# Three of layer 1's seven product blocks in three float32r passes each, the blocks at later steps, and one buffer for the diagonal blocks

## The chip, the cores and the metric

The kernel runs on one core of a Trainium2 chip. The metric is the device time of one execution in microseconds; the kernel before is given by the median of three runs. TensorE is PE in the profile, VectorE DVE, ScalarE ACT, GpSimd POOL, and SyncE, which only issues DMAs here, SP.

## The reference

A batch of 1024 rows looks up 40 fields of 16 numbers each. Three layers of a compressed interaction network follow, and a small dense network (400 to 512 to 256 to 1):

```python
e = stack([tbl_f[ids[:, f]] for f in range(40)], axis=1)     # (1024, 40, 16)
x = e
for k in (k0, k1, k2):                                        # (128, 40, 40), (128, 128, 40) twice
    x = einsum('bhd,bmd,ohm->bod', x, e, k)                   # (1024, 128, 16)
    outputs.append(sum(x, axis=-1))                           # (1024, 128)
z = concatenate(outputs, axis=1)
h = relu(concatenate([z, dense_ctx], axis=1) @ W_top1 + b_top1)
h = relu(h @ W_top2 + b_top2)
y = h @ W_top3
```

Everything is float32.

## The kernel before, in words

**Tiling.** The batch is cut into 8 tiles of 128 rows, a tile into 4 groups of 32 rows, a group into 4 chunks of 8 rows. A group has 32 x 16 = 512 columns (row and embedding position), a chunk 128. Groups are counted through in this text, from 0 to 31. Tile 0 and tile 7 are written out; tiles 1 to 6 are one loop on each engine, so that the loop jumps back ahead of groups 8, 12, 16, 20 and 24.

**Steps.** In each group every engine walks through the same 40 steps, 10 for each chunk (`in_steps`). At a step it first does what a list of others says for this step, and then its share of the bank of this step. The places in the lists (`BLOCK_AT`, `PRODUCT_AT`, `X_HIGH` and so on) are numbers of steps and the whole order is written out by hand; engines meet only through semaphores.

**Layer 2, the bulk.** The product of layer 1's result x with k1 (128 x 5120) fills 10 banks of 512 columns for each chunk. PE writes a bank in three matmuls (lines 750 to 752) on float32r operands: x and k1 are each split into a high half (a copy to float32r) and a low half (the rest), and high x high, high x low and low x high are added up. Five PSUM banks Y form a ring: the bank of step s may be written once the bank of step s - 5 has been read. The even banks are read by ACT, which scales them by the embedding (four instructions of 128 columns, line 590); POOL adds ACT's five results to one with four additions (lines 375 and 379). The odd banks belong to the chunk before; DVE reads them and folds them into that sum (four instructions of 128 columns at line 465, called a fold here), and its first fold of a chunk waits for POOL's last addition. At the start of each chunk DVE sums the sum of the chunk before last over its four parts (`sum_x2`, line 449); six steps later PE multiplies the result with that chunk's block-diagonal matrix of embeddings, eBlk (`make_G`, line 671), and ACT copies it out (`copy_G`). The bank of step 6 needs the fold of step 1, the bank of step 16 that of step 11.

**Layer 1, for the next group.** prod holds seven blocks of 120 partitions x 512 columns: embeddings loaded by DMA in shifted order (`load_shifts`) and multiplied by DVE with eRep (`product`, line 429: block 0 a group ahead at step 31, blocks 1 and 2 at step 1, 3 and 4 at step 11, 5 and 6 at step 21). PE adds them up in the bank pX1 by one float32 matmul for each block (`add_block`, line 659, at the steps of `BLOCK_AT`), which the profile shows as two instructions. Then ACT copies pX1 to xH (`x_high`, line 541), DVE makes xL (`x_low`, line 435) and sums pX1 over the embedding positions (`sum_z1`, line 441). PE's step 0 of the next group waits for xL, and its block 0 there for the sum.

**eBlk.** It has two halves, for even and odd groups. SP fills a half with eight DMAs (`load_blocks`) once ACT has copied the transposed embeddings eT of that group at step 22 of the group before. `make_G` of a group's first chunk stands at step 26 of that group and waits for the eight.

**SP's queue** in a group: store the gathered rows of the group after next, load them back in three layouts, load prod's blocks 0 to 3 for it (each waits until PE has used the block of the group before it), fill eBlk, load blocks 4 to 6.

**Layer 3** (line 683) and the dense network run beside this, spread over the steps of the following tile.

## Time and profile before

| | |
|---|---|
| median of 3 runs | 1332.68 us (1331.91 to 1334.24) |
| the profiled execution, its own time | 1336.12 us |
| its span | 1334.0 us |
| mean granted TensorE clock | 0.997 |
| PE busy | 1286.6 us (96%) |
| DVE, POOL, ACT busy | 1036.2, 995.3, 813.3 us |

Busy is the share of the span in which an engine has an instruction in work; for PE the ends of matmuls are modelled and neighbours overlap, so the distance between starts says what a matmul occupies. An instruction's idle time before it is put down to what released it.

### The profile page before, as it was taken

What the parts mean: (1) busy time and instruction counts of PE and PEld (TensorE: products, weight loads), DVE (VectorE), ACT (ScalarE), POOL (GpSimd) and SP (SyncE); (2) the same over time, 40 slices, a digit from 0 to 9 for tenths busy, and PEclk for the clock granted to TensorE, in tenths of its full rate; (3) what the DMA queues carried; (4) which work ended last, traced back from release to release, by engine and by line L of the source; (5) the groups of instructions that cost most, each with busy time, mean ns of one, the idle gap of its engine ahead of it and who ended that gap; (6) DMA issues with size and microseconds to landing.
All of it is one profiled execution on the core that took longest, in us unless ns stands there. A gap on an engine that the chain in (4) does not pass through costs nothing.

```text
span 1334.0 us, 25971 instructions
## 1 busy us (share of the span) xinstructions
PE 1286.6 (96%) x5536; PEld 974.9 (73%) x5536; DVE 1036.2 (78%) x2983; ACT 813.3 (61%) x2806; POOL 995.3 (75%) x867
## 2 busy tenths in 40 slices
PE   2899999999999999999999999999999999999998
PEld 1577777777677776777777777777767777777787
DVE  3688888877878878888787788888788787666563
ACT  2566666666666665666666666666666666655562
POOL 7889888877787887777787778788777777754441
PEclk9999999999999999999999999999999999999999
DMA  6363222222222222122122222212222221210000
GB/s 192 82 193 105 58 55 60 68 71 59 60 69 49 53 68 70 48 68 67 39 64 69 70 48 69 65 39 65 70 64 54 68 55 46 66 47 23 3 1 1
DMA packets 136351, 84.12 MB, mean 63 GB/s; under 512 B 94175, under 2 KB 104671, under 8 KB 135968
## 3 DMA queue, kind: packets, MB, share of 16 engines
q1 hardware_dynamic: 125984, 80.28, 20.9%
q0 software_dynamic: 10240, 2.64, 2.6%
q14 instruction: 108, 0.88, 0.2%
q8 instruction: 19, 0.31, 0.1%
HBM read 76.31 MB, written 3.94 MB: 60 GB/s over the span
## 4 chain that ended last, share of the span: by engine, by line
PE 86%; DVE 6%; issue 4%; POOL 2%; DMA 1%; ACT 1%; DVEq 0%; SPq 0%; ACTq 0%; POOLq 0%
PE Y L750 20%; PE Y L752 19%; PE Y L751 19%; PE pX L659 13%; PE pG L671 5%; PE pP L683 4%; DVE acc L465 4%; DVE prod L429 2%; POOL acc L379 1%; POOL rows L347 1%; PE pP L728 1%; PE pG L683 1%; ACT scaled L590 1%; PE pP L723 0%; PE pP L721 0%
## 5 line engine op out<-in xcount | busy, mean ns | idle before, releaser
L590 ACT ACTIVATE scaled<-Y,eT 128x128 f32<-128x128 f32 x2560 | 731.3, 372 | 466.7 <-PE Y L752 449.1
L465 DVE SCALAR_TENSOR_TENSOR acc<-Y,eT,acc 128x128 f32<-128x128 f32 x2560 | 702.6, 342 | 236.1 <-PE Y L752 227.7
L750 PE MATMUL Y<-k1H,xH 128*128 128x512 f32 x1280 | 635.2, 496 | 4.7 <-DVE acc L465 2.3
L379 POOL TENSOR_TENSOR acc<-acc,scaled 128x512 f32<-128x512 f32 x384 | 498.6, 1299 | 146.0 <-ACT scaled L590 135.9
L752 PE MATMUL Y<-k1H,xL 128*128 128x512 f32 x1280 | 503.1, 393 | 0.0
L751 PE MATMUL Y<-k1L,xH 128*128 128x512 f32 x1280 | 501.6, 392 | 0.0
L347 POOL DMA_INDIRECT rows<-in_table,idx x300 | 299.4, 998 | 50.1 <-issue 23.0
L750 PEld LDWEIGHTS Y<-k1H,xH 128*128 128x128 f32 x1280 | 241.6, 189 | 96.6 <-issue 47.7
L751 PEld LDWEIGHTS Y<-k1L,xH 128*128 128x128 f32 x1280 | 242.6, 190 | 86.4 <-issue 51.7
L752 PEld LDWEIGHTS Y<-k1H,xL 128*128 128x128 f32 x1280 | 240.3, 188 | 56.1
L375 POOL TENSOR_TENSOR acc<-scaled 128x512 f32<-128x512 f32 x128 | 166.4, 1300 | 106.3 <-ACT scaled L590 105.7
L659 PE MATMUL pX<-prod,w 120*128 120x512 f32 x448 | 230.4, 597 | 10.6 <-DVE prod L429 10.6
L429 DVE TENSOR_TENSOR prod<-prod,eRep 120x512 f32<-120x512 f32 x224 | 170.0, 791 | 8.6 <-DMA prod<-e 8.6
L449 DVE TENSOR_REDUCE x<-acc 128x128 f32<-128x512 f32 x128 | 138.1, 1079 | 14.5 <-issue 9.7
L683 PEld LDWEIGHTS pP<-G,k 128*128 128x128 f32 x560 | 105.4, 188 | 28.9
L659 PEld LDWEIGHTS pX<-prod,w 120*128 120x128 f32 x448 | 83.2, 190 | 34.7 <-DVE prod L429 14.6
L683 PE MATMUL pP<-G,k 128*128 (+1 forms) x560 | 107.0, 272 | 0.0
L671 PE MATMUL pG<-eBlk,x 128*128 128x328 f32 x256 | 92.0, 441 | 1.7 <-DVE x L449 1.6
L546 ACT ACTIVATE G<-pG 128x328 f32 (+1 forms) x128 | 59.1, 462 | 4.7 <-PE pG L671 4.7
L671 PEld LDWEIGHTS pG<-eBlk,x 128*128 128x128 f32 x256 | 48.2, 189 | 13.1 <-DVE x L449 2.3
L811 PE MATMUL pP<-ident 128*128 128x128 f32 x16 | 3.8, 429 | 26.4 <-DMA eRep<-e 26.4
L347 POOL DMA_INDIRECT rows<-in_table,idx_all x20 | 24.4, 1221 | 6.1 <-issue 5.8
(64 smaller groups left out, 278.4 us busy)
## 6 DMA issues: line engine op xcount, KB each, us to landing
prod<-e SPq DMA_DIRECT2D x224, 240.0 KB
eRep<-e SPq DMA_DIRECT2D x32, 240.0 KB
rows<-in_table,idx POOLq DMA_INDIRECT x300
eBlk<-eT SPq DMA_DIRECT2D x256, 10.0 KB
e<-rows SPq DMA_DIRECT2D x192, 20.0 KB
G<-in_k SPq DMA_DIRECT2D x1, 2560.0 KB, 10.8
mixed<-e SPq DMA_DIRECT2D x64, 40.0 KB
k<-in_k SPq DMA_DIRECT2D x1, 2560.0 KB, 9.5
```

The costliest lines, as they stand in the source:

```text
L347: pool.indirect_dma_start(rows[:, half, q, :], None, table, bass.IndirectOffsetOnAxis(which, 0)).then_inc(gathered[half], 16)
L375: pool.tensor_tensor(total, scaled[:, 0, :], scaled[:, 1, :], ALU.add).then_inc(add_done, 1)
L379: pool.tensor_tensor(total, total, scaled[:, i, :], ALU.add).then_inc(add_done, 1)
L429: dve.tensor_tensor(prod[:, j, :], prod[:, j, :], eRep[:, g % 2, :], ALU.mult).then_inc(prod_ready, 1)
L465: dve.scalar_tensor_tensor(total, Y[s % RING][:, q * H:(q + 1) * H], eT[:, g % 2, c, m:m + 1], total, ALU.mult, ALU.add).then_inc(stt_done, 1)
L590: o = act.activation(scaled[:, a, q * H:(q + 1) * H], Y[s % RING][:, q * H:(q + 1) * H], ACT.Copy, scale=eT[:, g % 2, c, m:m + 1])
L659: pe.matmul(pX1[:, :], w0[:, j, :], prod[:, j, :], start=j == 0, stop=j == BLOCKS - 1).then_inc(prod_used, 1)
L671: pe.matmul(pG[:, 0:GCOLS], x2[:, t % 2, :], eBlk[:, g % 2, c, :, :].rearrange("n b m -> n (b m)"), start=True, stop=True).then_inc(g_ps, 1)
L683: a = pe.matmul(bank[:, 0:TILE_B], k2[:, m, :], G[:, bass.ds(T % 2, 1), m, :].rearrange("h one b -> h (one b)"), start=m == 0, stop=m == M ...
L750: pe.matmul(y_, xH[:, half, x], k1H[:, w], start=True, stop=False)
L751: pe.matmul(y_, xH[:, half, x], k1L[:, w], start=False, stop=False)
L752: return pe.matmul(y_, xL[:, half, x], k1H[:, w], start=False, stop=True)
```

## The change

Three blocks of the seven, 2, 4 and 6, go through PE in halves as layer 2 does: ACT rounds the product to prodH (`round_product`, at steps 5, 15 and 25), DVE subtracts to get prodL (`product_rest`, at steps 9, 19 and 29, ahead of the fold that stands at the same step), and PE runs three float32r matmuls in place of the float32 one. Their weights wS are split once at the start. It holds for the groups from 2 on. PE's blocks move from steps 2, 5, 8, 15, 18, 25, 28 to 2, 8, 13, 18, 23, 28, 33. ACT's `x_high` moves from step 34 to 35, DVE's `x_low` from 36 to 37 and `sum_z1` from 38 to 39; DVE has no fold at even steps, so on DVE these two keep their place between the same folds. eBlk becomes one buffer, which SP fills for the current group when `make_G` of the last chunk of the group before (step 16) is done, between the loads of blocks 2 and 3.

```diff
--- before.py
+++ after.py
@@ -56,8 +56,15 @@
 
 AHEAD_AT = 31
 PRODUCT_AT = [None, 1, 1, 11, 11, 21, 21]
-BLOCK_AT = [2, 5, 8, 15, 18, 25, 28]
-X_HIGH, X_LOW, SUM_Z1 = 34, 36, 38
+SPLIT = (2, 4, 6)
+EARLY = 2
+ROUND_AT = [5, 15, 25]
+REST_AT = [9, 19, 29]
+BLOCK_AT = [2, 8, 13, 18, 23, 28, 33]
+X_HIGH, X_LOW, SUM_Z1 = 35, 37, 39
 
 PRODUCT_LATE = [13, 16, 19, 22, 25, 28, 31]
 BLOCK_LATE = [16, 19, 22, 25, 28, 31, 34]
@@ -119,6 +126,11 @@
         wide = sb("wide", [WIDE, B + 512], f32r)
         dense, w1d = wide[:, 0:B], wide[:, B:B + 512]
 
+        wS = sb("wS", [PR, len(SPLIT), 2, H], f32r, align=LINE)
+        prodH = sb("prodH", [PR, NG], f32r, align=LINE)
+        prodL = sb("prodL", [PR, NG], f32r, align=LINE)
         eT = sb("eT", [128, 2, CHUNKS, M])
         eRep = sb("eRep", [PR, 2, NG], align=LINE)
         prod = sb("prod", [PR, BLOCKS, NG], align=LINE)
@@ -127,7 +139,7 @@
         scaled = sb("scaled", [128, ABANKS, BANK_M * H], align=LINE)
         acc = sb("acc", [128, ACCS, BANK_M, H], align=LINE)
         x2 = sb("x2", [128, 2, H], align=LINE)
-        eBlk = sb("eBlk", [128, 2, CHUNKS, CHUNK_B, GM], align=LINE)
+        eBlk = sb("eBlk", [128, CHUNKS, CHUNK_B, GM], align=LINE)
         G = sb("G", [H, 2, GM, TILE_B], align=LINE)
         z1 = sb("z1", [H, B])
         z2 = sb("z2", [H, B])
@@ -172,6 +184,10 @@
         blk_clear = sem("blk_clear")
         prod_ready = sem("prod_ready")
         prod_used = sem("prod_used")
+        wS_high = sem("wS_high")
+        wS_ready = sem("wS_ready")
+        prod_high = sem("prod_high")
+        prod_rest = sem("prod_rest")
         xH_ready = sem("xH_ready")
         xL_ready = sem("xL_ready")
         z1_ready = sem("z1_ready")
@@ -227,6 +243,9 @@
         def is_late(T, g):
             return is_tile(T, 0) and g == 0
 
+        def is_early(T, g):
+            return is_tile(T, 0) and g < EARLY
 
 
         def fills(T, g):
@@ -291,10 +310,14 @@
             def load_blocks(T, g):
                 T, g = group_at(T, g)
                 S = T * GROUPS + g
-                sp.wait_ge(eT_ready, S + 1)
+                if due(S):
+                    sp.wait_ge(g_ps, CHUNKS * S)
+                else:
+                    sp.wait_ge(eT_ready, 1)
                 for b in range(CHUNK_B):
                     n = slice(b * D, (b + 1) * D)
-                    sp.dma_start(eBlk[n, g % 2, :, b, 0:M], eT[n, g % 2, :, :]
+                    sp.dma_start(eBlk[n, :, b, 0:M], eT[n, g % 2, :, :]
                                  ).then_inc(eBlk_in[g % 2], 16)
 
             def group(T, g, load, blocks):
@@ -302,11 +325,11 @@
                     store_rows(T, g + 2)
                     load_e(T, g + 2)
                     load_rep(T, g + 2)
-                    load_shifts(T, g + 2, 0, 4)
+                    load_shifts(T, g + 2, 0, 3)
                 if blocks:
-                    load_blocks(T, g + 1)
+                    load_blocks(T, g)
                 if load:
-                    load_shifts(T, g + 2, 4, BLOCKS)
+                    load_shifts(T, g + 2, 3, BLOCKS)
 
             def load_weights():
                 sp.dma_start(k2[:, :, :], k2_in).then_inc(tail_in, 16)
@@ -319,7 +342,7 @@
             def tile(T):
                 last = is_tile(T, TILES - 1)
                 for g in range(GROUPS):
-                    group(T, g, not last or g < GROUPS - 2, not last or g < GROUPS - 1)
+                    group(T, g, not last or g < GROUPS - 2, not is_tile(T, 0) or g > 0)
                     if is_tile(T, 0) and g == 0:
                         load_weights()
 
@@ -332,7 +355,7 @@
             load_e(0, 1)
             load_rep(0, 1)
             load_shifts(0, 1, 0, BLOCKS)
-            sp.wait_ge(blk_clear, 3)
+            sp.wait_ge(blk_clear, 2)
             load_blocks(0, 0)
             all_tiles(sp, tile)
 
@@ -407,16 +430,15 @@
 
         @block.vector
         def _(dve):
-            dve.memset(eBlk[:, :, :, :, :], 0.0).then_inc(blk_clear, 1)
+            dve.memset(eBlk[:, :, :, :], 0.0).then_inc(blk_clear, 1)
             dve.wait_ge(w0_in, 32)
             w0flat = w0[:, :, :].rearrange("p j h -> p (j h)")
             dve.tensor_tensor(w0flat, w0flat, w0b, ALU.add).then_inc(w0_ready, 1)
             dve.wait_ge(blk_clear, 1)
             dve.wait_ge(consts_in, 32)
-            for half in range(2):
-                dve.tensor_copy(eBlk[:, half, :, :, M],
-                                mask[:, None, :].to_broadcast([128, CHUNKS, CHUNK_B])
-                                ).then_inc(blk_clear, 1)
+            dve.tensor_copy(eBlk[:, :, :, M],
+                            mask[:, None, :].to_broadcast([128, CHUNKS, CHUNK_B])
+                            ).then_inc(blk_clear, 1)
             dve.wait_ge(k1_high, 1)
             dve.tensor_tensor(k1L[:, :], k1raw, k1H[:, :].bitcast(f32),
                               ALU.subtract).then_inc(k1_ready, 1)
@@ -428,6 +450,13 @@
                 dve.wait_ge(shift_in[j], 16 * (T * GROUPS + g + 1))
                 dve.tensor_tensor(prod[:, j, :], prod[:, j, :], eRep[:, g % 2, :],
                                   ALU.mult).then_inc(prod_ready, 1)
+            def product_rest(T, g, k):
+                T, g = group_at(T, g)
+                S = T * GROUPS + g
+                dve.wait_ge(prod_high, len(SPLIT) * (S - EARLY) + k + 1)
+                dve.tensor_tensor(prodL[:, :], prod[:, SPLIT[k], :], prodH[:, :].bitcast(f32),
+                                  ALU.subtract).then_inc(prod_rest, 1)
 
             def x_low(T, g):
                 T, g = group_at(T, g)
@@ -486,6 +515,9 @@
                     for j in range(0 if late else 1, BLOCKS):
                         others.append(((PRODUCT_LATE if late else PRODUCT_AT)[j],
                                        lambda j=j: product(T, g + 1, j)))
+                    if not late:
+                        for k in range(len(SPLIT)):
+                            others.append((REST_AT[k], lambda k=k: product_rest(T, g + 1, k)))
                     others.append((X_LOW_LATE if late else X_LOW, lambda: x_low(T, g + 1)))
                     others.append((SUM_Z1_LATE if late else SUM_Z1, lambda: sum_z1(T, g + 1)))
                 if nxt2:
@@ -501,6 +533,11 @@
                 product(0, 0, j)
             x_low(0, 0)
             sum_z1(0, 0)
+            dve.wait_ge(wS_high, 1)
+            for k, j in enumerate(SPLIT):
+                d = dve.tensor_tensor(wS[:, k, 1, :], w0[:, j, :], wS[:, k, 0, :].bitcast(f32),
+                                      ALU.subtract)
+            d.then_inc(wS_ready, 1)
             dve.wait_ge(wide_high, 1)
             for rows_, columns in ((slice(64, 64 + D), slice(0, B)),
                                    (slice(32, 32 + D), slice(B, B + 512))):
@@ -518,6 +555,10 @@
             act.preload_act_table(ACT.Relu)
             act.wait_ge(k1_loaded, 16)
             act.activation(k1H[:, :], k1raw, ACT.Copy).then_inc(k1_high, 1)
+            act.wait_ge(w0_ready, 1)
+            for k, j in enumerate(SPLIT):
+                a = act.activation(wS[:, k, 0, :], w0[:, j, :], ACT.Copy)
+            a.then_inc(wS_high, 1)
             act.wait_ge(wide_in, 16)
             act.activation(wide[:, :], wide_raw, ACT.Copy).then_inc(wide_high, 1)
 
@@ -539,6 +580,16 @@
                 if due(S - 1):
                     act.wait_ge(y_dve, DBANKS * CHUNKS * (S - 1))
                 act.activation(xH[:, g % 2, :], pX1[:, :], ACT.Copy).then_inc(xH_ready, 1)
+            def round_product(T, g, k):
+                T, g = group_at(T, g)
+                S = T * GROUPS + g
+                n = len(SPLIT) * (S - EARLY) + k
+                act.wait_ge(prod_ready, BLOCKS * S + SPLIT[k] + 1)
+                if due(n):
+                    act.wait_ge(prod_used, BLOCKS * (S if k else S - 1) + SPLIT[k - 1] + 1)
+                act.activation(prodH[:, :], prod[:, SPLIT[k], :], ACT.Copy).then_inc(prod_high, 1)
 
             def copy_G(K, T, t):
                 act.wait_ge(g_ps, K + 1)
@@ -609,6 +660,9 @@
                     others.append((PREP_COPY, lambda: copy_eT(T, g + 1)))
                     others.append((X_HIGH_LATE if is_late(T, g) else X_HIGH,
                                    lambda: x_high(T, g + 1)))
+                    if not is_late(T, g):
+                        for k in range(len(SPLIT)):
+                            others.append((ROUND_AT[k], lambda k=k: round_product(T, g + 1, k)))
                 if last:
                     for n, at in enumerate(DENSE_AT):
                         if min((at + 2) // GSTEPS, GROUPS - 1) == g:
@@ -656,8 +710,18 @@
                 if j == 0 and due(S):
                     pe.wait_ge(xL_ready, S)
                     pe.wait_ge(z1_ready, S)
-                pe.matmul(pX1[:, :], w0[:, j, :], prod[:, j, :], start=j == 0,
-                          stop=j == BLOCKS - 1).then_inc(prod_used, 1)
+                if j in SPLIT and not is_early(T, g):
+                    k = SPLIT.index(j)
+                    if is_tile(T, 0) and g == EARLY:
+                        pe.wait_ge(wS_ready, 1)
+                    pe.wait_ge(prod_rest, len(SPLIT) * (S - EARLY) + k + 1)
+                    pe.matmul(pX1[:, :], wS[:, k, 0, :], prodH[:, :], start=False, stop=False)
+                    pe.matmul(pX1[:, :], wS[:, k, 1, :], prodH[:, :], start=False, stop=False)
+                    pe.matmul(pX1[:, :], wS[:, k, 0, :], prodL[:, :], start=False,
+                              stop=j == BLOCKS - 1).then_inc(prod_used, 1)
+                else:
+                    pe.matmul(pX1[:, :], w0[:, j, :], prod[:, j, :], start=j == 0,
+                              stop=j == BLOCKS - 1).then_inc(prod_used, 1)
 
             def make_G(K, T, t, prepared=None):
                 g, c = divmod(t, CHUNKS)
@@ -669,7 +733,7 @@
                 if due(K):
                     pe.wait_ge(g_copied, K)
                 pe.matmul(pG[:, 0:GCOLS], x2[:, t % 2, :],
-                          eBlk[:, g % 2, c, :, :].rearrange("n b m -> n (b m)"), start=True,
+                          eBlk[:, c, :, :].rearrange("n b m -> n (b m)"), start=True,
                           stop=True).then_inc(g_ps, 1)
 
             def z3_part(T, m, bank):
```

## Rows read from the trace of the kernel before

**Rows 1.** The page's first part: busy time, share of the span, instructions.
```profile
PE 1286.6 (96%) x5536; PEld 974.9 (73%) x5536; DVE 1036.2 (78%) x2983; ACT 813.3 (61%) x2806; POOL 995.3 (75%) x867
```
**Rows 2.** Waits of PE: waiter, what released it, us in total, times, longest.
```profile
PE pX L659 <- DVE prod L429: 10.6, 8, 2.4
PE Y L750 <- DVE acc L465: 2.3, 6, 0.8
```
**Rows 3.** Timeline of PE, group 9, steps 4 to 6: start, us, instruction.
```profile
383.12 0.39 PE L752 MATMUL Y<-k1H,xL 128*128 128x512 f32 x1
383.35 1.02 PE L659 MATMUL pX<-prod,w 120*128 120x512 f32 x2
...
384.45 0.40 PE L751 MATMUL Y<-k1L,xH 128*128 128x512 f32 x1
...
384.91 0.71 PE L671 MATMUL pG<-eBlk,x 128*128 128x328 f32 x2
385.22 0.65 PE L750 MATMUL Y<-k1H,xH 128*128 128x512 f32 x1
385.70 0.40 PE L751 MATMUL Y<-k1L,xH 128*128 128x512 f32 x1
```
**Rows 4.** Timeline of DVE, group 9, from the end of group 8 to step 9.
```profile
380.27 1.06 DVE L449 TENSOR_REDUCE x<-acc 128x128 f32<-128x512 f32 x1
381.24 1.94 DVE L429 TENSOR_TENSOR prod<-prod,eRep 120x512 f32<-120x512 f32 x2
383.11 3.22 DVE L465 SCALAR_TENSOR_TENSOR acc<-Y,eT,acc 128x128 f32<-128x128 f32 x12
387.37 1.13 DVE L465 SCALAR_TENSOR_TENSOR acc<-Y,eT,acc 128x128 f32<-128x128 f32 x4 [1.05 <-PE Y L752]
389.62 1.13 DVE L465 SCALAR_TENSOR_TENSOR acc<-Y,eT,acc 128x128 f32<-128x128 f32 x4 [1.11 <-PE Y L752]
```
**Rows 5.** Timeline of POOL in the same stretch.
```profile
380.74 1.28 POOL L379 TENSOR_TENSOR acc<-acc,scaled 128x512 f32<-128x512 f32 x1
...
387.68 1.29 POOL L379 TENSOR_TENSOR acc<-acc,scaled 128x512 f32<-128x512 f32 x1 [1.40 <-ACT scaled L590]
```
**Rows 6.** Timeline of DVE, start of group 8, after a jump back.
```profile
343.14 1.05 DVE L449 TENSOR_REDUCE x<-acc 128x128 f32<-128x512 f32 x1 [1.94 <-issue]
344.10 2.35 DVE L429 TENSOR_TENSOR prod<-prod,eRep 120x512 f32<-120x512 f32 x2
346.38 4.21 DVE L465 SCALAR_TENSOR_TENSOR acc<-Y,eT,acc 128x128 f32<-128x128 f32 x16
```
**Rows 7.** Timeline of PE in group 8, steps 4 to 6.
```profile
343.39 0.39 PE L752 MATMUL Y<-k1H,xL 128*128 128x512 f32 x1
344.84 1.13 PE L659 MATMUL pX<-prod,w 120*128 120x512 f32 x2 [1.06 <-DVE prod L429]
...
347.55 0.50 PE L750 MATMUL Y<-k1H,xH 128*128 128x512 f32 x1 [0.33 <-DVE acc L465]
```
**Rows 8.** Timeline of PE, the same place in groups 12 and 24.
```profile
502.05 1.50 PE L659 MATMUL pX<-prod,w 120*128 120x512 f32 x2 [2.38 <-DVE prod L429]
...
971.92 1.13 PE L659 MATMUL pX<-prod,w 120*128 120x512 f32 x2 [2.39 <-DVE prod L429]
```
**Rows 9.** One stretch: us, busy (count) of PE, PEld, DVE, ACT, POOL, clock, DMA, GB/s.
```profile
502.70:506.00 3.30, 3.30 (x8) 2.08 (x7) 3.30 (x11) 0.00 (x0) 1.02 (x2) 0.50 0.36 37
```
**Rows 10.** Groups by line: busy us, mean ns, idle before and releasers.
```profile
L429 DVE TENSOR_TENSOR prod<-prod,eRep 120x512 f32<-120x512 f32 x224 | 170.0, 791 | 8.6 <-DMA prod<-e 8.6
L541 ACT ACTIVATE xH<-pX 128x512 fp32r<-128x512 f32 x32 | 19.8, 618 | 2.3 <-PE pX L659 2.3
```
**Rows 11.** Timeline of SP's issues, and the DMA view's time to landing.
```profile
402.00 5.22 SPq L297 DMA_DIRECT2D eBlk<-eT  x8
...
ident<-in_ident SPq DMA_DIRECT2D x1, 64.0 KB, 4.7
```
**Rows 12.** SP's longest wait: us in total, times, longest.
```profile
SPq L254 <- DMA rows<-in_table,idx: 383.7, 30, 15.6
```

## The prediction

> **What bounds the kernel now.** First the page's busy shares [rows 1]: PE has work in 96% of the span, DVE in 78%, POOL in 75%, ACT in 61%. Then PE's waits: in the steady part PE waits for DVE's products eight times (10.6 us) and for DVE's folds six times (2.3 us) [rows 2]. Then the timelines, which say what a matmul occupies: its own length counts twice where neighbours overlap, so I take distances between starts. A float32r pass of 512 columns occupies 0.23 us (383.12 to 383.35) and a bank 0.69. From the float32 block's start at 383.35 to the second pass of the next bank at 384.45 are 1.10 us, of which 0.23 is that bank's first pass: a block occupies 0.87 us. A make_G likewise: 385.70 - 384.91 - 0.23 = 0.56 us [rows 3]. So an ordinary group is as long as PE's work in it, and a microsecond off PE is a microsecond off the time until a fold comes too late for the ring. The place where that happens is step 6, whose bank needs the fold of step 1. DVE's chain ahead of that fold is long: the sum of x2, then two products, then the fold. In group 9 the fold ends at 383.11 + 1.12 (a twelve-instruction row of 3.22 us is three folds less overlap; one alone takes 1.13) = 384.23 [rows 4], and PE's bank of step 6 starts at 385.22 [rows 3]: 1.0 us to spare. After a jump back nothing is to spare: DVE loses 1.94 us to the jump, the two products take 2.35 us, the fold runs from 346.38 to about 347.50 [rows 6], and PE, which had waited 1.06 us for a product before block 1, then waits 0.33 us more and starts step 6 at 347.55 [rows 7]. Two waits in sequence, then, with the fold as the later one.
>
> **The split itself.** Three passes at 0.23 are 0.69 us in place of 0.87: 0.18 us saved. Groups 2 to 31 have three such blocks, 90 in all: 90 x 0.18 = 16.2 us. The passes here have 120 rows and the trace has no float32r pass with 120, so the bounds are 0.23 us (the passes beside it) and half the float32 block, 0.435, from the same rows, by which a block would cost 1.31 and the change lose 40 us. I take 0.23: a pass of the ordinary banks has the same 512 columns.
>
> **ACT's and DVE's added work.** ACT rounds 90 blocks at about 0.62 us, the length of x_high, which copies the same 512 columns to the same type [rows 10]: 56 us on an engine with 39% idle, placed between two banks. DVE subtracts 90 times. The nearest row is the product, also two operands in SBUF and 120 x 512, at a mean of 0.79 us [rows 10]: 71 us, which brings DVE from 1036 to about 1107 us busy, 83%. What hides it is the gap before the fold it is put ahead of: DVE is done with step 7's fold at 387.37 + 1.13 = 388.50 and waits 1.11 us for PE before step 9's [rows 4]. But POOL's addition runs then, from 387.68 to 388.97 [rows 5]. The product that starts at 381.24 while POOL adds until 382.02 shows what that does: with its successor it takes 1.94 us [rows 4, 5] where two alone would take some 1.3, so it began to move only once POOL was done. By that the subtraction runs from 388.97 to about 389.65, against 389.62 when the fold started: covered, with nothing left. The other chunks' additions are placed so that DVE would be 0 to 0.4 us late; what absorbs it is the ring, whose fold of step 11 is now later by that much and had, as step 1's, about a microsecond to spare in ordinary groups, less in the groups after a jump. I charge 1 us for all; the bounds are 0 and, if each of 90 came 0.2 us through, 18.
>
> The Trainium skill (SBUF — State Buffer, section "Who interferes with whom") says that a VectorE instruction with two SBUF inputs and a GpSimd instruction that reads SBUF exclude each other, and that the second one issued "fully blocks". Behind the row above stands just this rule, and it speaks against the change, since it adds 90 such VectorE instructions at a place where POOL adds; without it DVE's subtraction would end at 389.2 and leave 0.4 us.
>
> **The blocks' new steps.** In an ordinary group the block of step 5 leaves the stretch between the fold of step 1 and the bank of step 6. That bank's spare microsecond shrinks by 0.87 to 0.1 [rows 3, 4]. The block is paid at step 8 either way, so the move is neutral: 0. After a jump back it is not. PE is done with step 4 at 343.39 + 0.23 = 343.62, then does bank 5 and make_G (0.69 + 0.56) and stands at 344.87, to wait for the fold until 347.50: 2.6 us in one piece [rows 6, 7]. Step 6 starts no earlier than now, because the fold does not move, but block 1 was done inside today's waits and now comes after them. So the wait for the product, which the change seems to take away, is replaced by a longer one for the fold, at a price of 0.87 us. Four of the five jumps pay it in full, 3.5 us; in group 12, where a lowered clock (below) already made PE later than the fold, I take half of it, 0.4: 3.9 together. Groups 1 to 4, which also wait or nearly wait there (two of the six fold waits [rows 2] are in them), pay between 0 and 0.87 each; I take 2.2 for the four, from 0 to 3.5.
>
> **TensorE's clock.** The wait of 2.38 us in group 12 was followed by a stretch of 0.50 of the clock, the 1.2 GHz level [rows 9]; one of 2.39 us in group 24 was not, its block taking 1.13 us against 1.50 in group 12 [rows 8]. Comparing these two groups the lowered clock costs about 1.0 us where it falls partly on work that had to wait anyway. The new waits are about 2.6 us at three of the jumps and at the other two longer by 2.39 - 1.06 = 1.3 us, the difference between today's waits [rows 7, 8]: nearly 4 us. I take three dips where one was: 2 x 1.0 = 2.0 us, from 0 to 4.
>
> **SP and eBlk.** SP fills eBlk after step 16's make_G and PE needs it at step 26: ten banks and two blocks lie between, 6.9 + 0.87 + 0.69 = 8.5 us at least. The eight issues take 5.22 us, and a landing follows: at most the 4.7 us of a 64 KB load at the crowded start [rows 11], more likely about 1 for 10 KB. I take it as in time, cost 0. The loads of blocks 3 to 6 come later by the eight issues and the later steps; their products stand a full group off or nearly. SP's next task, the storing of rows, waits 12.8 us a time for POOL's gathers (383.7 / 30) [rows 12], which hides the 3 to 4 us by which SP now gets there later. ACT's x_high, one bank later, and DVE's x_low meet as before: DVE's place between folds is unchanged, cost 0, and if xH came late, some tenths of a microsecond. The smaller memset, and six short instructions for wS at the start, lie beside the wait for the first rows: 0.
>
> **The sum.** -16.2 + 1.0 + 3.9 + 2.2 + 2.0 = -7.1 us. The profiled execution took 1336.12 us for a span of 1334.0, so it would take 1329.0; it was 3.4 us above the median of the runs, and from the median 1332.68 - 7.1 = 1325.6 us. A measurement of this kernel can tell about 0.2%, 2.7 us, from no change.
>
> **The rivals.**
> *A, the forecast*: 1325.6, by its bounds 1320 to 1331. Chance 0.58.
> *B, the split pays in full*: the waits after the jumps do not grow, because the products there come earlier or the fold does, and no clock dip is added; then 16.2 us less 0 to 4 remain, about 1318. For it: ordinary groups show no other limit. Against it: at 347.55 PE waited for the fold, which no edit brings forward. Chance 0.13.
> *C, the gain is eaten at step 6*: with 0.1 us to spare there, a shift of POOL's additions costs half the 0.54 us that each of the 23 ordinary groups saves, 6 us: 1332, no change. Chance 0.12.
> *D, slower: DVE and POOL hold each other up*: each subtraction waits out an addition of 1.3 us (1.3 + 0.68 - 1.11 = 0.87 us late at the last fold), and also holds up POOL's last addition, on which the next chunk's first fold waits; that fold then misses the ring at steps 6 and 16. It decides from 0.08 us lost for each of the 90, where the 7 us are gone; at 0.2 us, 18 in place of 1, the time is 1332.7 + 10 = 1343. For it: the addition in progress in rows 5; against it: POOL has 25% idle and the fold of step 11 about a microsecond. This is the skill's rule at work (same page and section). Chance 0.11.
> *E, eBlk comes late*: with landings of 4.7 us, 9.9 against 8.5, 1.4 us in each of 31 groups, 43 us less the 7: 1369. Chance 0.03.
> *F, a pass of 120 rows isn't cheap, and the change does not do what it says*: 40 us more in place of 16 less, 1332.7 + 49 = 1382. Chance 0.03.
>
> **Range and chances.** A and B lie below 1330 but for the top of A; C is within 0.2% or just off it. The range from 1317 to 1337 leaves out the far half of B, most of D, E and F: 0.2. Faster by over 0.2%: most of A (0.55), B (0.13) and a part of C (0.05), 0.73. Within 0.2%: 0.12. Slower: D, E, F, less the mildest D, plus the sharpest C: 0.15.
>
> **What would show it.** The start distance across a split block, 0.69 us in place of 0.87, is the first thing to read; ordinary groups shorter by 0.54 us. PE's waits: none left for DVE's products after the jumps, and instead waits on folds of about 2.6 and 4 us, 16 us together, with step 6 there right behind the end of a fold. Two or three stretches of clock 0.5. Subtractions of mean 1.1 to 1.4 us, not 0.68, with POOL adding beside them, and the last fold of a chunk starting at most 0.4 us behind its bank. No wait of make_G for a DMA. I am wrong if ordinary groups don't shorten (C, D or F), if PE waits for folds at steps 6 or 16 all over the kernel (D), or if the waits after the jumps stay as short as they are (B).

## The result, and the profile after

| | before | changed |
|---|---|---|
| median | 1332.13 us (6 runs, 1330.18 to 1334.24) | 1352.51 us (6 runs, 1347.79 to 1357.10) |
| ratio | | 1.0154, 95% interval 1.0129 to 1.0179 |
| profiled execution, its span | 1336.12, 1334.0 us | 1355.27, 1353.5 us |
| mean granted TensorE clock | 0.997 | 0.987 |

The change makes the kernel 20 us slower where 7 us faster was forecast; the time lies outside the range. The page's first part of the changed kernel, beside [rows 1]:

```profile
PE 1283.3 (95%) x5626; PEld 996.9 (74%) x5626; DVE 1164.8 (86%) x3075; ACT 860.8 (64%) x2899; POOL 1021.6 (75%) x867
```

PE's busy time fell by 3 us and the span grew by 19.5 us. DVE took 129 us more, not the 71 us reckoned. The waits of PE, which answer to [rows 2]:

```profile
PE Y L814 <- DVE acc L494: 25.7, 16, 3.7
PE pG L735 <- DMA eBlk<-eT: 7.0, 1, 7.0
PE pX L723 <- DVE prod L451: 3.1, 2, 2.9
```

The waits for products (10.6 us before) are nearly gone, those for folds went from 2.3 to 25.7 us, and one wait for eBlk is new. Groups by line, beside [rows 10]:

```profile
L451 DVE TENSOR_TENSOR prod<-prod,eRep 120x512 f32<-120x512 f32 x224 | 184.0, 853 | 8.0 <-DMA prod<-e 8.0
...
L458 DVE TENSOR_TENSOR prodL<-prod,prodH 120x512 fp32r<-120x512 f32 x90 | 128.2, 1424 | 0.0
...
L592 ACT ACTIVATE prodH<-prod 120x512 fp32r<-120x512 f32 x90 | 58.1, 645 | 12.7 <-DVE prod L451 12.7
```

A subtraction takes 1.42 us on average, just above the 1.1 to 1.4 that was written down as a sign, and not one of the 90 took 0.68.

**Where it went, group by group.** The length of a group is the distance between PE's starts at its step 0 and the next one's, read from the timelines of both profiled executions (us):

| groups | before | changed | sum of differences |
|---|---|---|---|
| first start of group 0 | 38.8 | 39.3 | +0.5 |
| 0 | 36.6 | 40.1 | +3.5 |
| 1 | 36.2 | 45.7 | +9.4 |
| 2, 3, 4 | 36.5, 36.6, 38.0 | 37.8, 37.6, 38.6 | +2.8 |
| 8, 12, 16, 20, 24 | 39.4, 41.7, 39.3, 39.3, 40.7 | 42.6, 43.6, 44.9, 43.6, 42.2 | +16.6 |
| the 18 ordinary ones (5 to 7, 9 to 11, and so on; group 27: 39.8 and 39.3) | 38.96, 39.06, 38.49 | 38.39, 38.47, 38.00 | -9.9 |
| 28 to 31 | | | -1.4 |
| behind the last bank | | | -2.1 |

The ordinary groups shortened by 0.49 to 0.59 us each, as forecast (0.54). The split block can be read off PE's timeline in group 1, beside [rows 3]:

```profile
100.28 0.40 PE L718 MATMUL pX<-prodH,wS 120*128 120x512 f32 x1
100.52 0.40 PE L719 MATMUL pX<-prodH,wS 120*128 120x512 f32 x1
100.75 0.39 PE L720 MATMUL pX<-prodL,wS 120*128 120x512 f32 x1
100.98 0.40 PE L814 MATMUL Y<-k1H,xH 128*128 128x512 f32 x1
```

From 100.28 to 100.98 are 0.70 us for three passes, where one float32 block occupied 0.87. The gain is there. It is lost in groups 1 to 4, 8, 12, 16, 20 and 24, in four ways: eBlk's load, the longer wait for the fold with the clock behind it, held subtractions, and a first product held more often.

**Group 1: eBlk.** The timelines of SP and of PE:

```profile
94.75 3.11 SPq L273 DMA_DIRECT2D e<-rows  x6
...
103.34 5.30 SPq L320 DMA_DIRECT2D eBlk<-eT  x8
```
```profile
102.82 0.39 PE L816 MATMUL Y<-k1H,xL 128*128 128x512 f32 x1
110.20 1.43 PE L735 MATMUL pG<-eBlk,x 128*128 128x328 f32 x2 [6.99 <-DMA eBlk<-eT]
```

SP stands in the storing of group 3's rows until POOL has gathered them, at 94.75, though eBlk was free from step 16 on (94.15). It works through its queue and reaches eBlk at 103.34. PE wanted it at 103. The make_G behind the wait takes 1.43 us, not 0.71: the clock is down. Its stretches around the wait (columns as in [rows 9]):

```profile
100.00:103.00 3.00, 3.00 (x14) 2.27 (x13) 2.96 (x7) 2.01 (x9) 2.82 (x3) 1.00 0.39 97
...
110.50:115.00 4.50, 4.50 (x11) 2.97 (x10) 0.77 (x3) 1.47 (x5) 0.77 (x1) 0.50 0.32 104
```

**Group 8: the wait for the fold.** The timelines of DVE, of POOL and of PE after the jump, in this order, beside [rows 6, 7]:

```profile
357.56 1.06 DVE L478 TENSOR_REDUCE x<-acc 128x128 f32<-128x512 f32 x1 [2.07 <-issue]
358.55 3.59 DVE L451 TENSOR_TENSOR prod<-prod,eRep 120x512 f32<-120x512 f32 x2
362.06 4.29 DVE L494 SCALAR_TENSOR_TENSOR acc<-Y,eT,acc 128x128 f32<-128x128 f32 x16
```
```profile
358.62 1.29 POOL L398 TENSOR_TENSOR acc<-scaled 128x512 f32<-128x512 f32 x1
359.99 1.60 POOL L402 TENSOR_TENSOR acc<-acc,scaled 128x512 f32<-128x512 f32 x1
```
```profile
358.79 0.71 PE L735 MATMUL pG<-eBlk,x 128*128 128x328 f32 x2
363.23 0.50 PE L814 MATMUL Y<-k1H,xH 128*128 128x512 f32 x1 [3.72 <-DVE acc L494]
...
364.90 1.91 PE L723 MATMUL pX<-prod,w 120*128 120x512 f32 x2
```

The first wait, for block 1's product, is gone; PE runs on through make_G and stops for 3.72 us. The two products took 3.59 us, not 2.35: the first alone took 1.92 us in place of 0.68, with POOL's addition recorded beside it. And the block behind the wait takes 1.91 us in place of 1.02: the granted clock fell, as it did behind this wait in all five groups behind a jump.

**Group 12: a held subtraction.** The timelines of DVE and of POOL from step 19 on:

```profile
534.16 2.29 DVE L458 TENSOR_TENSOR prodL<-prod,prodH 120x512 fp32r<-120x512 f32 x1
536.37 1.11 DVE L494 SCALAR_TENSOR_TENSOR acc<-Y,eT,acc 128x128 f32<-128x128 f32 x4
537.52 1.07 DVE L478 TENSOR_REDUCE x<-acc 128x128 f32<-128x512 f32 x1
538.51 2.38 DVE L451 TENSOR_TENSOR prod<-prod,eRep 120x512 f32<-120x512 f32 x2
540.82 4.31 DVE L494 SCALAR_TENSOR_TENSOR acc<-Y,eT,acc 128x128 f32<-128x128 f32 x16
```
```profile
534.60 3.00 POOL L402 TENSOR_TENSOR acc<-acc,scaled 128x512 f32<-128x512 f32 x2
```

The subtraction lasts 2.29 us and pushes the next products into another pair of additions; the fold of step 21 starts at 540.82, and PE's step 26 starts 2.2 us behind its step 25, of which 0.81 us are recorded as a wait. In groups 2, 3, 4, 12, 16, 20 and 24 this distance is 2.2 to 2.5 us; `nosub` below shows 1.0 without subtractions, and groups shorter by 1.1 to 1.3 us.

### The profile page after: what moved, and what is told of

Read it like the earlier page. It is cut to its first block, busy times and chain, and to the rows that moved or that the text cites. A ratio compares the mean times of both kernels' runs of the same rounds, so it can differ in the third digit from the quotient of the medians.

```text
span 1353.5 us, 26683 instructions
## 1 busy us (share of the span) xinstructions
PE 1283.3 (95%) x5626; PEld 996.9 (74%) x5626; DVE 1164.8 (86%) x3075; ACT 860.8 (64%) x2899; POOL 1021.6 (75%) x867
## 4 chain that ended last, share of the span: by engine, by line
PE 82%; DVE 6%; issue 4%; POOL 3%; DMA 2%; SPq 1%; ACT 1%; DVEq 0%; POOLq 0%; ACTq 0%
PE Y L814 20%; PE Y L816 19%; PE Y L815 19%; PE pX L723 7%; PE pP L747 4%; PE pG L735 4%; DVE prod L451 3%; DVE acc L494 3%; POOL acc L402 2%; PE pX L718 1%; PE pX L719 1%; PE pX L720 1%; POOL rows L370 1%; ACT scaled L641 1%; PE pP L792 1%
## 5 line engine op out<-in xcount | busy, mean ns | idle before, releaser
L814 PE MATMUL Y<-k1H,xH 128*128 128x512 f32 x1280 | 598.5, 468 | 28.1 <-DVE acc L494 25.7
L370 POOL DMA_INDIRECT rows<-in_table,idx x300 | 319.9, 1066 | 50.0 <-issue 24.1
L451 DVE TENSOR_TENSOR prod<-prod,eRep 120x512 f32<-120x512 f32 x224 | 184.0, 853 | 8.0 <-DMA prod<-e 8.0
L478 DVE TENSOR_REDUCE x<-acc 128x128 f32<-128x512 f32 x128 | 138.0, 1078 | 15.2 <-issue 10.4
L723 PE MATMUL pX<-prod,w 120*128 120x512 f32 x268 | 142.4, 614 | 3.2 <-DVE prod L451 3.1
L458 DVE TENSOR_TENSOR prodL<-prod,prodH 120x512 fp32r<-120x512 f32 x90 | 128.2, 1424 | 0.0
L592 ACT ACTIVATE prodH<-prod 120x512 fp32r<-120x512 f32 x90 | 58.1, 645 | 12.7 <-DVE prod L451 12.7
L723 PEld LDWEIGHTS pX<-prod,w 120*128 120x128 f32 x268 | 51.9, 197 | 18.5 <-DVE prod L451 6.6
## 6 DMA issues: line engine op xcount, KB each, us to landing
G<-in_k SPq DMA_DIRECT2D x1, 2560.0 KB, 11.4
k<-in_k SPq DMA_DIRECT2D x1, 2560.0 KB, 11.4
```

The costliest lines, as they stand in the source:

```text
L370: pool.indirect_dma_start(rows[:, half, q, :], None, table, bass.IndirectOffsetOnAxis(which, 0)).then_inc(gathered[half], 16)
L451: dve.tensor_tensor(prod[:, j, :], prod[:, j, :], eRep[:, g % 2, :], ALU.mult).then_inc(prod_ready, 1)
L723: pe.matmul(pX1[:, :], w0[:, j, :], prod[:, j, :], start=j == 0, stop=j == BLOCKS - 1).then_inc(prod_used, 1)
L814: pe.matmul(y_, xH[:, half, x], k1H[:, w], start=True, stop=False)
```

## The experiments

Two theories went in. **Theory 1**: the split pays, and the loss is in separate places: eBlk's load in group 1, the long wait for the fold after each jump with the clock it lowers, and held-up subtractions in a few groups. **Theory 2**: DVE's subtractions, held up by POOL's additions, are what makes the folds late, and through them everything else. Each ratio is against the kernel before on the same chip, whose median was 1334.63 us beside pos_only, nosub, blkfirst and prodlate, 1335.29 us beside block5, both, best and late_nosplit, and 1334.94 us beside warm. The ratio is that of the mean times with the profiled execution left out, so it differs a little from the quotient of the medians. Beside the changed kernel it was 1332.13 us, 2.5 to 3.2 us less. So where an experiment's median is set against the changed kernel's 1352.51 us below, its gain is some 3 us larger by the ratios.

**pos_only**, the steps alone, on the kernel before:

```diff
-BLOCK_AT = [2, 5, 8, 15, 18, 25, 28]
-X_HIGH, X_LOW, SUM_Z1 = 34, 36, 38
+BLOCK_AT = [2, 8, 13, 18, 23, 28, 33]
+X_HIGH, X_LOW, SUM_Z1 = 35, 37, 39
...
-                    load_shifts(T, g + 2, 0, 4)
+                    load_shifts(T, g + 2, 0, 3)
...
-                    load_shifts(T, g + 2, 4, BLOCKS)
+                    load_shifts(T, g + 2, 3, BLOCKS)
```


> The kernel before with only the steps moved: PE's blocks at 2, 8, 13, 18, 23, 28, 33, x_high, x_low and sum_z1 a step later, prod's block 3 loaded behind eBlk; two eBlk buffers, no split. Theory 1 (the loss after the jumps comes from block 1, which now stands behind the long wait for the fold, and from the clock that this wait lowers): ordinary groups unchanged at 38.5 to 39.1 us, groups 8, 12, 16, 20 and 24 longer by 2 to 4 us each, group 1 without its 7 us wait for a DMA; about 1332 + 14 = 1346 us. Theory 2 (VectorE's subtractions, which share a port with GpSimd, are what makes the folds late): no loss, 1332 us, within 2.

Measured: 1346.25 us (1343.52 to 1350.55), ratio 1.0078 (1.0048 to 1.0108). PE's first wait there:

```profile
PE Y L750 <- DVE acc L465: 17.6, 9, 3.6
```

Ordinary groups 38.89, 39.00 and 38.43 us, the five behind a jump 44.3, 44.2, 41.8, 40.1 and 43.9, group 1 at 36.5. The new steps, with block 3 loaded behind eBlk, lose 12 us with no subtraction in the kernel. Theory 2 fails as the whole story.

**nosub**, the changed kernel without the subtractions. prodL is written once, from other numbers, so the result lacks the low part of three blocks:

```diff
-                        for k in range(len(SPLIT)):
-                            others.append((REST_AT[k], lambda k=k: product_rest(T, g + 1, k)))
+                        pass
...
+            dve.tensor_tensor(prodL[:, :], w0flat[:, 0:512], w0flat[:, 256:768],
+                              ALU.subtract).then_inc(prod_rest, 1)
...
-                    pe.wait_ge(prod_rest, len(SPLIT) * (S - EARLY) + k + 1)
+                        pe.wait_ge(prod_rest, 1)
+                    pe.wait_ge(prod_high, len(SPLIT) * (S - EARLY) + k + 1)
```


> The changed kernel without VectorE's 90 subtractions: prodL is written once at the start and PE multiplies that, so the low part of three blocks is left out of the result; PE waits for ACT's rounding instead. Theory 1: the waits behind the jumps and in group 1 stay, only the 1.1 us waits of step 26 in groups 2, 3, 4, 12, 16, 20 and 24 go, 1352 - 8 = 1344 us. Theory 2: the folds are in time again, the waits behind the jumps shrink to 2.6 us without a lowered clock, about 1325 us.

Measured: 1342.11 us (1337.20 to 1348.95), ratio 1.0073 (1.0044 to 1.0102); 10 us less than the changed kernel. The profiled execution is the fastest of the five. The distance from step 25 to 26 in groups 2, 3, 4, 12, 16, 20 and 24 is back from 2.2 to 2.5 us to about 1.0: the waits at step 26 are the subtractions'. The groups 2, 3 and 4 are shorter for it by 1.3, 1.3 and 1.2 us, group 12 by 1.1. The waits after the jumps and in group 1 stay. Two groups show the price of the steps by itself: in 8 and 20 the first product was not held (0.68 us) and the clock stayed up, though PE waited 2.5 us (timeline of PE, group 8):

```profile
352.09 0.75 PE L737 MATMUL pG<-eBlk,x 128*128 128x328 f32 x2
355.32 0.50 PE L816 MATMUL Y<-k1H,xH 128*128 128x512 f32 x1 [2.48 <-DVE acc L494]
```

They are 39.69 and 39.65 us long against 39.38 and 39.31 before: +0.3, the 0.87 for block 1 less the 0.54 of the split.

**blkfirst**, one edit in SP's queue on the changed kernel:

```diff
             def group(T, g, load, blocks):
+                if is_tile(T, 0) and g == 1:
+                    load_blocks(T, g)
+                    blocks = False
                 if load:
```


> The changed kernel with one edit in SP's queue: in group 1 the eight loads of eBlk stand ahead of the storing of rows, which waits for GpSimd's gathers until 94.8 us. Theory 1: PE's wait of 7.0 us for eBlk in group 1 goes, and with it the lowered clock behind it; group 1 shrinks from 45.6 to about 36 us, 1352.5 - 9.5 = 1343 us. Theory 2 says nothing else than 1352: the wait would be replaced by the next one.

Measured: 1346.39 us (1344.83 to 1347.50), ratio 1.0089 (1.0060 to 1.0118). Group 1 fell from 45.65 to 36.09 us, as expected. The profiled executions differ by 10.4 us (1355.27 and 1344.83), the medians by 6.1, and by the ratios (1.0154 and 1.0089) it is 8.7 us where 9.5 were expected. In the profiled execution group 24 is 2.2 us longer than in the changed kernel (44.4), its first product being held now, and group 12 shorter by 2.7 (40.9), with no lowered clock: what happens behind a jump differs from execution to execution by 2 to 3 us a group. So I take eBlk's price from group 1, not from the medians. SP's timeline shows the load where it should be:

```profile
93.18 5.65 SPq L320 DMA_DIRECT2D eBlk<-eT  x8
98.87 3.11 SPq L273 DMA_DIRECT2D e<-rows  x6
```

**prodlate**, the products of blocks 1 and 2 behind the first fold:

```diff
-PRODUCT_AT = [None, 1, 1, 11, 11, 21, 21]
+PRODUCT_AT = [None, 3, 5, 11, 11, 21, 21]
...
-ROUND_AT = [5, 15, 25]
+ROUND_AT = [7, 15, 25]
```


> The changed kernel with VectorE's products of blocks 1 and 2 moved from step 1, ahead of the chunk's first fold, to steps 3 and 5, behind it, and ACT's rounding of block 2 from step 5 to 7. Theory 1: the first fold after a jump ends 3.6 us earlier relative to the sum, PE waits under 1 us at step 6 of groups 8 to 24 and its clock stays up there; minus 3 to 4 us in each of five groups and about 1 in groups 2 to 4: 1352 - 18 = 1334 us. Theory 2: the contention only moves by a step, 1350 us.

Measured: 1332.75 us (1331.04 to 1335.73), ratio 0.9984 (0.9966 to 1.0001). The fold of step 1 ends 5.9 us after PE's step 0 of group 8 (352.56), not 9.35; the five groups are 39.2 us each and none has a lowered clock. Here 20 us went with three numbers. New in it: 2.8 us in place of 1.0 between steps 15 and 16 of these groups and of 2 to 4, for the fold of step 11 now stands behind two products that take 2.37 us, where they took 1.28 in the changed kernel (DVE's timeline, group 8):

```profile
357.37 1.12 DVE L494 SCALAR_TENSOR_TENSOR acc<-Y,eT,acc 128x128 f32<-128x128 f32 x4
...
365.74 2.37 DVE L451 TENSOR_TENSOR prod<-prod,eRep 120x512 f32<-120x512 f32 x2
```

**block5**, block 1 back where it was:

```diff
-BLOCK_AT = [2, 8, 13, 18, 23, 28, 33]
+BLOCK_AT = [2, 5, 13, 18, 23, 28, 33]
```


> The changed kernel with PE's block 1 back at step 5 instead of 8. Theory 1: after a jump the wait is cut in two by 0.87 us of work, as in the kernel before, so the five groups save 0.9 us each and one or two of the lowered clocks; ordinary groups unchanged: 1352 - 7 = 1345 us. Theory 2 (the held-up products alone make these groups long, wherever block 1 stands): 1352 us.

Measured: 1348.98 us (1347.85 to 1351.28), ratio 1.0107 (1.0086 to 1.0127). The groups behind a jump are 41.7, 41.7, 40.4, 42.6 and 41.7 us, 8.9 us less together, and the clock fell in one of the five, not in all. Step 6 starts no earlier in group 8 (9.41 us after step 0, as in the changed kernel). My expectation of unchanged ordinary groups missed: groups 6, 10, 14 and so on came to 39.3 us, 0.9 more each, and in group 10 PE waits 0.60 us for the fold at step 16, where the changed kernel has no such wait. That takes back 5 of the 8.9 us; the profiled spans differ by 4.0.

**both**, blkfirst's and prodlate's edits together:

> The edits of blkfirst and prodlate together on the changed kernel. Theory 1 (eBlk's late load in group 1 and the products ahead of the chunk's first fold are two separate losses): they add up; from prodlate's 1332.8 the 10 us of group 1 go (46.2 to about 36), 1323 us. Theory 2 (one hides behind the other): 1330 us.

Measured: 1324.95 us (1323.82 to 1326.32), ratio 0.9927 (0.9906 to 0.9947). Group 1 at 36.7 us, the five at 39.2. It is 7.8 us less than prodlate, where 10 were expected and theory 2 allowed 3: the two losses add up but for a rest of 2 us.

**best**, as both (the lines are set against both), with each chunk's products behind its first fold:

```diff
-PRODUCT_AT = [None, 3, 5, 11, 11, 21, 21]
+PRODUCT_AT = [None, 3, 5, 13, 15, 23, 25]
...
-ROUND_AT = [7, 15, 25]
+ROUND_AT = [7, 17, 27]
```


> As both, with the products of blocks 3 to 6 also moved behind the chunk's first fold (steps 13, 15, 23, 25) and the rounding of blocks 4 and 6 to steps 17 and 27. Theory 1: the 1.8 us that PE waited at step 16 in groups 2, 3, 4, 8, 12, 16, 20 and 24 of prodlate goes, 8 x 1.8 = 14 us, as that wait is for the fold of step 11 behind two held-up products; 1310 us. Theory 2 (contention with GpSimd only moves): within 3 us of both.

Measured: 1313.33 us (1312.77 to 1314.15), ratio 0.9841 (0.9825 to 0.9857): faster than both kernels. PE's waits and the page's first part:

```profile
PE pX L726 <- DVE prod L454: 3.0, 2, 2.8
PE Y L817 <- DVE acc L497: 1.8, 6, 0.8
```
```profile
PE 1273.2 (97%) x5626; PEld 989.1 (75%) x5626; DVE 1160.9 (88%) x3075; ACT 861.0 (66%) x2899; POOL 1053.8 (80%) x867
```

The waits for folds are down from 25.7 to 1.8 us, with DVE as long at work as in the changed kernel, 1160.9 us and 1164.8. What DVE's time went to did change: a subtraction takes 0.91 us on average in place of 1.42, a product 1.06 in place of 0.85. The products still meet POOL's additions, but no longer ahead of the first fold. The groups behind a jump are 37.6 to 37.9 us.

**late_nosplit**, pos_only with PRODUCT_AT = [None, 3, 5, 13, 15, 23, 25]:

> pos_only (no split, two eBlk buffers, the new steps of PE's blocks) with the products at steps 3, 5, 13, 15, 23 and 25. Theory 1: the waits after the jumps go here too, 1346 - 14 - 5 (what the kernel before waits itself) = 1326 us, and the split is worth the difference of some 16 us to best. Theory 2: 1340 us or more, as the lost time belongs to PE's block steps and not to the products'.

Measured: 1326.82 us (1326.13 to 1327.23), ratio 0.9942 (0.9923 to 0.9961). So on the steps of pos_only the products' places are worth 19 us (1346.3 to 1326.8); both moves together are worth 8 on the kernel before. The split, with its one eBlk buffer, brings another 13.5 us (1326.8 to 1313.3), 2.7 less than the 16.2 reckoned. What the products' places do without the new steps was not run.

**warm**, the changed kernel with PE kept at work in the wait:

```diff
+            def keep_warm(T):
+                pe.wait_ge(z3_ready, T - 1)
+                for _ in range(10):
+                    pe.matmul(pP[:, :], k1H[:, 0:H], k1H[:, 0:512], start=True, stop=True)
...
+                if not zero and not last and g == 0:
+                    others.append((MAKE_G, lambda: keep_warm(T)))
```


> The changed kernel with ten float32r matmuls of 512 columns (2.3 us) that nobody reads, into the free bank pP, at step 6 of groups 4, 8, 12, 16, 20 and 24, between make_G and the bank that waits for the fold. The wait for the fold is 2.6 or 3.8 us long after a jump, so they fit in it. If the lowered clock behind these waits costs what I read from the trace (1.7, 1.6, 2.9, 1.6 and 1.4 us in groups 8 to 24), it stays up, those groups shrink by that and the time falls by 9 us, to 1343 us, with the fold's end unmoved. If the clock is only a companion of late folds, the time stays at 1352 us or rises; in group 4, where the wait is under 1 us, the ten cost about 1.5 us either way.

Measured: 1345.31 us (1343.25 to 1346.15), ratio 1.0088 (1.0068 to 1.0108), 7.2 us less than the changed kernel for adding 60 matmuls. Timeline of PE in group 8:

```profile
357.43 2.73 PE L804 MATMUL pP<-k1H 128*128 128x512 f32 x10
361.38 0.51 PE L819 MATMUL Y<-k1H,xH 128*128 128x512 f32 x1 [1.23 <-DVE acc L494]
...
362.86 1.02 PE L723 MATMUL pX<-prod,w 120*128 120x512 f32 x2
```

Step 6 comes no earlier (9.44 us after step 0, against 9.41), and the block behind it takes 1.02 us, not 1.91. The clock fell behind none of the five jumps; the groups are 41.0, 40.8, 42.1, 40.8 and 42.1 us, 10.2 us less together, and group 4 is 1.8 longer.

## Why the prediction was wrong, step by step

**The split: right.** 0.70 us for 0.87, and 0.49 to 0.59 us off each ordinary group against 0.54.

**The block's new step: right in mechanism, and in size after a jump.** "The wait for the product ... is replaced by a longer one for the fold, at a price of 0.87 us": nosub's groups 8 and 20 show +0.31 and +0.34 where 0.87 - 0.54 = 0.33 follows. In groups 1 to 4 it was half of what I took: pos_only's four are together 1.0 us longer than before, and I had 2.2.

**"I take it as in time, cost 0" (eBlk): the step that failed first, 9.6 us.** The 8.5 us at least between the steps and the 5.22 us of issues held for a steady group: in group 9 SP issues from 412.23 to 417.44, and step 26 starts at 422.17 without a wait. What was left out is where SP stands when step 16 comes. I counted its wait for POOL's gathers only as cover for a later start; in group 1 that wait lasts until 94.75 and puts the load behind it. [rows 12] named the wait, and the text read it as free time. blkfirst shows it: 45.65 to 36.09 us. Rival E had the right resource with the wrong mechanism (slow landings in each of 31 groups).

**The clock: right in kind, 2.0 us more taken and about 8 more found.** I reckoned three dips of 1.0 us where one was. There was one in each of the five groups behind jumps, that of group 16 the longest. A group with the steps' price alone is 39.67 us long (nosub's groups 8 and 20). Taking that, a held first product (1.2) and the loss at step 26 (1.1) from each group leaves 1.7, 1.6, 2.9, 1.6 and 1.4 us, 9.2 in all; the kernel before had 1.0 of it, so 8.2 are new. warm, which only fills PE's wait, took 10.2 us out of these groups, of which 1.2 are one first product less that was held (three, not four), which leaves 9.0. The price of 1.0 came from one dip ahead of the wait for the fold, in part on work that had to wait anyway. Behind the longer wait the dips fell on work that did not: that is my reading of where the dips lie, not a thing that a run parts.

**The subtractions: 1 us taken, 8 found.** The row of the addition in progress [rows 5] was read rightly for one chunk, where 1.1 to 1.3 us for a subtraction are covered. Right behind it I called the other chunks "0 to 0.4 us late". In the changed kernel 15 of the 90 took 1.9 to 2.4 us, and in groups 2, 3, 4, 12, 16, 20 and 24 one of them passed its lateness on to the products, which ran into the next additions, and so to PE, 1.1 to 1.3 us each, 8.1 together. The spare microsecond was no sum of free time: here who was late met POOL once more. The rule of the Trainium skill that the prediction weighed (SBUF — State Buffer, "Who interferes with whom") is borne out by the 1.42 us mean against 0.68 for a product alone. That the second one issued is the one to wait does not show in the recorded starts each time (534.16 against 534.60). Rival D had the mechanism. Its own price, a loss at each of 90, did not come: ordinary groups absorbed all of it.

**The first product after a jump: not in the sum at all, about 2.4 us.** Before, it was held in two groups of five (1.97 and 1.94 us in groups 12 and 24, 0.68 in the others); in the changed kernel in four (1.86 to 1.93, and 0.68 in group 24). At 358.55 and 358.62 the product and POOL's addition are recorded 0.07 us apart. Which is served first varies from group to group and kernel to kernel: two held of five in nosub, three in pos_only, four in blkfirst. I took the two as a property of the groups ("at the other two longer by 2.39 - 1.06 = 1.3 us").

**What stays open.** Group 0 is 3.5 us longer in the changed kernel, with a wait of 2.9 us for a product (2.2 before) and a lowered clock behind it. In prodlate, block5 and warm, whose group 0 is the same code, it is 36.2, 39.9 and 36.4 us: so much does it differ between executions of one code. Why the clock falls behind one wait of 2.5 us and not behind another no run shows, nor which of a product and an addition that start together is served first.

**The account.** From the forecast of -7.1 us to the +19.4 of the profiled span: eBlk 9.6, the subtractions 8.1 where 1.0 was taken, the clock 8.2 where 2.0 was, the first product 2.4 where nothing was, the steps 5.4 where 6.1 was, and 1.9 at the two ends of the kernel (group 0 and its start 4.0 more, the tail 2.1 less). The forecast of the way was wrong because eBlk and the subtractions, set at or near nothing, came to 18 us, and the clock to 6 more than I took. The range reached 11.4 us above the forecast, room for one of the three.

## What to carry to other kernels

Where an engine bounds the time and has one stall with two causes in a row, taking the first away moves the whole wait to the second: work that was done between them then comes behind it. Here the longer idle piece was followed by a lowered clock in all five groups. The thing to move is what makes the second late, here the two products ahead of the fold (20 us for three numbers), and not the work that waited. When a transfer is made to depend on a late event in place of an early one, look in every stage, the first included, at which instruction its queue stands when that event comes.

## What the runs showed of the hardware

A lowered clock of TensorE followed waits of 2.5 us in some groups and not in others: nosub's group 8 waited 2.48 us and kept 1.0, its group 16 waited 2.45 us and did not. The clock fell in all five groups behind a jump in the changed kernel (waits of 2.46 to 3.72 us), and in none of them when ten unread matmuls, 2.73 us, filled most of the same wait.

A VectorE instruction with both inputs in SBUF can take longer by a GpSimd addition even when it is recorded as the earlier of the two: the subtraction at 534.16 against the addition at 534.60, the product at 358.55 against 358.62. In the changed kernel all 15 subtractions that are recorded with no addition in progress took 1.86 us or more, an addition starting 0.01 to 0.54 us behind each, and the 75 that started during one took 0.7 to 1.7. It is no rule: in best 34 are recorded with no addition in progress and take 0.67 to 0.68 us, and in 18 of these the addition that starts 0.29 to 0.41 us behind is the one that grows, from 1.29 us to 1.43 or more. A product shows the same. Timelines of DVE and of POOL in best, group 8:

```profile
347.30 0.68 DVE L454 TENSOR_TENSOR prod<-prod,eRep 120x512 f32<-120x512 f32 x1
```
```profile
347.44 1.69 POOL L405 TENSOR_TENSOR acc<-acc,scaled 128x512 f32<-128x512 f32 x1
```

Why the recorded order does not decide no run shows.
